# x1 turned before the projection, two q/k units inside it, and all norms in the MLP stage

## What was changed

PE turns x1 right behind the last values, into banks 0 to 2, which the last clip has left; DVE makes x1T (the high part) before the last head output and x1T_lo after it. The projection tiles move to the rotating banks 4 to 7 and stand in JOBS; q/k units 0 and 1 come between the projection tiles 2 and 3. DVE takes the statistics of h2 in two halves, and its eight norm units (`qk_unit`) all stand in the MLP stage, two behind each of the gate/up units 1 to 4; PE brings the norms back behind units 1 and 3 (before: behind q/k unit 6, and behind gate/up unit 1). x2 is turned into banks 2, 3 and 0. On ACT the three tanh stand behind sigmoids 0, 2 and 4 (before: ahead of sigmoid 0, behind 1 and 3), and the first arctan behind 6 (before: 5); the second normalisation's factors come one q/k unit later.

```diff
-        ANGLES_AT = {-1: (1, "tanh"), 1: (2, "tanh"), 3: (3, "tanh"), 5: (1, "atan"), 7: (2, "atan"), 9: (3, "atan")}
+        ANGLES_AT = {0: (1, "tanh"), 2: (2, "tanh"), 4: (3, "tanh"), 6: (1, "atan"), 7: (2, "atan"), 9: (3, "atan")}
...
         MASS_AT = {0: 1, 1: 2, 3: 3}
-        RSTD2_AT = 2
-        BACK_AT = 1
-        K_AT = {1: (4, 5), 2: (6, 7)}
+        RSTD2_AT = 3
+        BACK_AT = {1: 0, 3: 1}
+        K_AT = {1: (0, 1), 2: (2, 3), 3: (4, 5), 4: (6, 7)}
         MASS_U_AT = {5: 0, 6: 1}
...
         LAST_AT = 3
+        QK_FIRST = 2
+        XT_BANKS = {"x1T": (0, 1, 2), "x2T": (2, 3, 0)}
         V_AT = {4: 0, 5: 1, 6: 2, 7: 3}
...
         JOBS = []
-        for s in range(-1, G + 2):
+        for s in range(-1, G):
             if 0 <= s < G:
                 JOBS.append(("pv", s, 0, outT_ready, G, s))
-            if 0 < s <= G:
+            if s > 0:
                 JOBS.append(("out", s - 1, 0, o_ready, G, s - 1))
...
                 JOBS.append(("v", V_AT[s], 1, v_ready, 4, V_AT[s]))
-        JOBS += [("x1T", n, 2, x1T_ready, 3, n) for n in range(3)]
-        JOBS += [("qk", u, 2, raw_ready, 8, u) for u in range(8)]
-        JOBS += [("x2T", n, 0, x2T_ready, 3, n) for n in range(3)]
+        JOBS += [("out", G - 1, 0, o_ready, G, G - 1), ("oT", G - 2, 0, oT_ready, G, G - 2)]
+        JOBS += [("proj", t, 0, h2_ready, NR, t) for t in range(LAST_AT)]
+        JOBS.append(("oT", G - 1, 0, oT_ready, G, G - 1))
+        JOBS += [("qk", u, 2, raw_ready, 8, u) for u in range(QK_FIRST)]
+        JOBS += [("proj", t, 0, h2_ready, NR, t) for t in range(LAST_AT, NR)]
+        JOBS += [("qk", u, 2, raw_ready, 8, u) for u in range(QK_FIRST, 8)]
         JOBS += [("gu", (kind, u), 0, gate_ready if kind == "gate" else hid_ready, UNITS, u)
...
         def _(dve):
-            def moments(h, mv, done):
-                for t in range(NR):
-                    last = dve.bn_stats(stats[:, t, :], h[:, t, :])
+            def stats_of(h, tiles):
+                for t in tiles:
+                    dve.bn_stats(stats[:, t, :], h[:, t, :])
+            def means(mv, done):
                 dve.drain()
...
                 dve.wait_ge(h_loaded, 32 * (g + 1))
-                moments(h_in, mv1, mv1_ready)
-            def moments2(g):
-                dve.wait_ge(h2_ready, NR * (g + 1))
-                moments(h2, mv2, mv2_ready)
-            def turned(xT, xT_lo, stage, tr, high, ready, g):
+                stats_of(h_in, range(NR))
+                means(mv1, mv1_ready)
+            def turned_places(stage):
...
                 both = slice(0, CK)
-                tail = bank(4 + NUMBER[stage, CK] % 4, 4 * P).rearrange("p (c n) -> p c n", c=CK)
-                places = [[(slice(0, 4 * P), bank(4 + NUMBER[stage, n] % 4, 4 * P), n)] for n in range(CK)]
-                places += [[(slice(4 * P, 5 * P), tail[:, :, 0:P], both),
-                            (slice(5 * P, TG), tail[:, :, 2 * P - rest:2 * P], both)]]
-                for n, parts in enumerate(places):
+                banks = XT_BANKS[stage]
+                tail = bank(banks[CK], 4 * P).rearrange("p (c n) -> p c n", c=CK)
+                return [[(slice(0, 4 * P), bank(banks[n], 4 * P), n)] for n in range(CK)] + [
+                    [(slice(4 * P, 5 * P), tail[:, :, 0:P], both),
+                     (slice(5 * P, TG), tail[:, :, 2 * P - rest:2 * P], both)]]
+            def turned_high(xT, stage, tr, high, g):
+                for n, parts in enumerate(turned_places(stage)):
                     dve.wait_ge(tr, g * 3 + n + 1)
...
                     last.then_inc(high, 1)
-                for n, parts in enumerate(places):
+            def turned_low(xT, xT_lo, stage, high, ready, g):
+                for n, parts in enumerate(turned_places(stage)):
                     dve.wait_ge(high, g * 3 + n + 1)
...
                         dve.wait_ge(stored, 32 * it)
-                dve.tensor_tensor(h2[:, t, :], bank(t % 4, C), h_bias[:, t, :], ALU.add).then_inc(h2_ready, 1)
+                dve.tensor_tensor(h2[:, t, :], bank(4 + NUMBER["proj", t] % 4, C), h_bias[:, t, :], ALU.add).then_inc(h2_ready, 1)
...
                         normalise(x1, h_in, mv1, rstd1, mv1_ready, rstd1_ready, it + 2, x1_ready)
+                if proj:
+                    turned_high(x1T, "x1T", x1_tr, x1_high, it + 2)
                 if out_:
                     head_out(it, G - 1)
-                    for t in range(NR):
-                        residual(it, t, before)
                 if proj:
-                    turned(x1T, x1T_lo, "x1T", x1_tr, x1_high, x1T_ready, it + 2)
+                    turned_low(x1T, x1T_lo, "x1T", x1_high, x1T_ready, it + 2)
                 if out_:
-                    moments2(it)
+                    for tiles in (range(LAST_AT), range(LAST_AT, NR)):
+                        for t in tiles:
+                            residual(it, t, before)
+                        dve.wait_ge(h2_ready, NR * it + tiles[-1] + 1)
+                        stats_of(h2, tiles)
+                    means(mv2, mv2_ready)
                     normalise(x2, h2, mv2, rstd2, mv2_ready, rstd2_ready, it, x2_ready)
-                if proj:
-                    for u in range(4):
-                        qk_unit(it + 2, u)
-                if out_:
-                    turned(x2T, x2T_lo, "x2T", x2_tr, x2_high, x2T_ready, it)
+                    turned_high(x2T, "x2T", x2_tr, x2_high, it)
+                    turned_low(x2T, x2T_lo, "x2T", x2_high, x2T_ready, it)
                 for u in range(UNITS):
...
                     pe.wait_ge(unit_ready, 8 * (g + 1))
-                    if 0 in before:
-                        pe.wait_ge(h2_ready, it * NR)
                 else:
...
-            def turn(it, x, ready, stage, tr, g, before, now):
-                for n in range(3):
-                    b = claim(pe, it, before, now, stage, n)
+            def turn(it, x, ready, stage, tr, g, now):
+                if 1 in now:
+                    pe.wait_ge(clip_ready, (it + 2) * 2 * G)
+                for n, b in enumerate(XT_BANKS[stage]):
                     if n == 0:
                         pe.wait_ge(ready, g * NR + 4)
+                    elif stage == "x2T" and b == 0 and 2 in now:
+                        pe.wait_ge(n2_ln, 2 * (it + 2) + 1)
                     if n == 2:
...
                 g = it + 2
-                if k:
-                    pe.wait_ge(unit_ready, g * 8 + 4)
-                elif 0 in now:
-                    pe.wait_ge(h2_ready, (it + 1) * NR)
                 pe.wait_ge(sq_ready, g * 8 + 4 * k + 4)
...
-            def norms_back(it, k):
+            def norms_back(it, k, now):
                 g = it + 2
-                pe.wait_ge(inv_ready, g * 2 + k + 1)
+                if k:
+                    pe.wait_ge(unit_ready, g * 8 + 4)
+                else:
+                    pe.wait_ge(inv_ready, g * 2 + 2)
+                    if 0 in now:
+                        pe.wait_ge(x2T_ready, 3 * it + 3)
                 for i in range(4):
...
-            def project(it, t, now):
+            def project(it, t, before, now):
+                b = claim(pe, it, before, now, "proj", t)
                 pe.wait_ge(oT_ready, it * G + -(-(ROWS[t] + P) // S))
-                if t >= 4:
-                    pe.wait_ge(h2_ready, it * NR + t - 3)
-                elif t == 0 and 1 in now:
-                    pe.wait_ge(clip_ready, (it + 2) * 2 * G)
                 for c in range(CK):
-                    last = pe.matmul(bank(t % 4, C), oT[:, c, ROWS[t]:ROWS[t] + P], w.out[:, c, :],
+                    last = pe.matmul(bank(b, C), oT[:, c, ROWS[t]:ROWS[t] + P], w.out[:, c, :],
                                      start=(c == 0), stop=(c == CK - 1))
...
                         values(it, V_AT[s], before, now)
+                if 2 in now:
+                    turn(it, x1, x1_ready, "x1T", x1_tr, it + 2, now)
                 if 0 in now:
...
                     turn_o(it, G - 2, before, now)
-                    for t in range(NR):
-                        if t == LAST_AT:
-                            turn_o(it, G - 1, before, now)
-                        project(it, t, now)
+                    for t in range(LAST_AT):
+                        project(it, t, before, now)
+                    turn_o(it, G - 1, before, now)
+                for u in range(QK_FIRST if 2 in now else 0):
+                    qk_proj(it, u, before, now)
+                for t in range(LAST_AT, NR if 0 in now else LAST_AT):
+                    project(it, t, before, now)
                 if 2 in now:
-                    turn(it, x1, x1_ready, "x1T", x1_tr, it + 2, before, now)
-                    for u in range(7):
+                    for u in range(QK_FIRST, 8):
                         qk_proj(it, u, before, now)
...
                             head_sums(it, 0, now)
-                    norms_back(it, 0)
-                    qk_proj(it, 7, before, now)
```

(6 more changed lines are left out.)

## The program it belongs to

```python
h = concatenate([tokenizer(x), txt], axis=1)              # (64, 82, 256)
h = h + attn(layernorm(h))
h = h + ffn(layernorm(h))

def attn(x):                                              # 16 heads of 16 features
    q, k, v = split(x @ w_qkv.T + b_qkv)
    q, k = l2norm(q), l2norm(k)                           # per head
    cos = q @ k.T
    score = (1 + arccos(clip(cos))) ** -3.2
    kt = score / (row sums) / (column sums)
    return (kt / kt.sum(-1)) @ v @ w_out.T + b_out

def ffn(x):                                               # 768 hidden features
    return (silu(x @ w_gate.T) * (x @ w_up.T)) @ w_down.T
```

## Where the time went without the edit

| | |
|---|---|
| median of three runs | 1024.8 us (1023.74 to 1031.48) |
| the profiled execution | 1024.9 us, span 1022.5 us |
| PE busy | 814.7 us (80%) |
| ACT busy | 668.4 us (65%) |
| DVE busy | 648.0 us (63%) |
| POOL busy | 349.9 us (34%) |
| chain that ended last, by engine | ACT 31%, PE 27%, DVE 17% |

### Its profile

One profiled execution on the slowest core, in us unless ns is written; L12 is line 12 of the kernel. 1 busy time (PEld: TensorE's weight loads), 2 busy tenths in 40 slices (PEclk: granted clock), 3 DMA queues, 4 the chain that ended last, 5 costly groups with the idle time before them and its releaser, 6 DMA issues.

```text
span 1022.5 us, 17258 instructions
## 1 busy us (share of the span) xinstructions
PE 814.7 (80%) x6962; PEld 657.5 (64%) x6962; DVE 648.0 (63%) x1464; ACT 668.4 (65%) x753; POOL 349.9 (34%) x256
## 2 busy tenths in 40 slices
PE   4979552666378988898899888888988898787797
PEld 3844221555266966786678677766966786586696
DVE  0565643463576687678767777776687677665552
ACT  0212120499996799689778977896799688767210
POOL 3032331256165037205620642265037204700100
PEclk9989765777579999999999999999999998998989
DMA  9730001101001000200100010001000000100000
GB/s 298 280 107 0 1 10 34 62 1 31 1 2 36 28 1 28 63 1 4 56 32 1 28 32 32 2 28 38 26 2 27 32 1 2 46 13 1 28 1 26
DMA packets 23309, 36.84 MB, mean 36 GB/s; under 512 B 1424, under 2 KB 20496, under 8 KB 23104
## 3 DMA queue, kind: packets, MB, share of 16 engines
q1 hardware_dynamic: 21344, 29.40, 8.5%
q0 software_dynamic: 1888, 6.36, 2.0%
HBM read 30.05 MB, written 10.75 MB: 40 GB/s over the span
## 4 chain that ended last, share of the span: by engine, by line
ACT 31%; PE 27%; DVE 17%; issue 4%; POOL 2%; DVEq 1%; DMA 0%; SPq 0%; ACTq 0%
PE ps L1335 11%; ACT scores L990 7%; ACT scores L993 5%; PE ps L1299 5%; DVE key_mass L1149 5%; ACT scores L944 4%; ACT ln_one_plus_cos L943 4%; ACT scores L974 3%; PE ps L1348 3%; PE ps L1390 2%; ACT scores L977 2%; POOL scores L887 2%; DVE stats L1063 2%; ACT L1022 2%; PE ps L1284 1%
## 5 line engine op out<-in xcount | busy, mean ns | idle before, releaser
L887 POOL TENSOR_TENSOR scores<-ln_one_plus_cos,scores 82x1312 f32<-82x1312 f32 x64 | 190.6, 2989 | 58.3 <-ACT scores L944 58.3
L1348 PE MATMUL ps<-w_down,hidden 128*128 128x256 f32 x576 | 148.4, 412 | 22.8 <-DVE h L1140 22.5
L880 POOL TENSOR_TENSOR v_weighted<-v_weighted 82x256 f32<-82x256 f32 x64 | 39.1, 611 | 330.8 <-DVE v_weighted L1152 330.8
L1348 PEld LDWEIGHTS ps<-w_down,hidden 128*128 128x128 f32 x576 | 114.8, 206 | 44.8 <-DVE h L1140 25.0
L1115 DVE TENSOR_SCALAR scores<-ps 82x656 f32<-82x656 f32 x128 | 104.8, 828 | 28.1 <-PE ps L1270 28.1
L1149 DVE TENSOR_REDUCE key_mass<-scores 82x16 f32<-82x1312 f32 x64 | 95.3, 1489 | 21.4 <-ACT scores L993 21.4
L1335 PE MATMUL ps<-x2T,w_gate_up 128*128 128x328 f32 x384 | 93.3, 324 | 7.2 <-DVE sigmoid L1131 4.0
L1335 PE MATMUL ps<-x2T_lo,w_gate_up 128*128 128x328 f32 x384 | 90.7, 318 | 5.8 <-DVE x2T_lo L1093 5.8
L1335 PE MATMUL ps<-x2T,w_gate_up_lo 128*128 128x328 f32 x384 | 90.3, 316 | 0.0
L984 ACT ACTIVATE sigmoid<-ps 128x328 f32<-128x328 f32 x96 | 42.1, 439 | 72.3 <-PE ps L1335 72.0
L1131 DVE TENSOR_TENSOR sigmoid<-ps,sigmoid 128x328 f32<-128x328 f32 x96 | 47.1, 491 | 65.8 <-ACT sigmoid L984 65.8
(11 more groups left out here) (189 smaller groups left out, 1689.0 us busy)
## 6 DMA issues: line engine op xcount, KB each, us to landing
h_in<-tokens SPq DMA_DIRECT2D x8, 640.0 KB, 4.4
h_bias<-tokens SPq DMA_DIRECT2D x8, 640.0 KB, 4.4
out<-h SPq DMA_DIRECT2D x8, 640.0 KB, 3.3
tokens<-in_txt SPq DMA_DIRECT2D x1, 4928.0 KB, 36.7
patches<-in_patches SPq DMA_DIRECT2D x1, 2304.0 KB, 23.7
patches<-in_patches SPq DMA_DIRECT2D x1, 1536.0 KB, 17.0
h_in<-tokens SPq DMA_DIRECT2D x8, 128.0 KB, 4.3
h_bias<-tokens SPq DMA_DIRECT2D x8, 128.0 KB, 4.3
```

Of the source, the lines that this page charges most:

```text
L887: pool.tensor_tensor(sc[0:S, s, :], lnp[0:S, s % 2, :], sc[0:S, s, :], ALU.subtract).then_inc(x_ready, 1)
L1348: last = pe.matmul(bank(b, C), hid[:, k, ROWS[t]:ROWS[t] + P], w.d[:, k, :], start=(k == 0), stop=(k == HK - 1))
```

## On the chip

Change in run time: +0.6%.

The changed kernel took 1033.5 us (median of 7 runs, 1032.5 to 1035.1). The kernel before took 1029.4 us in the seven runs that this is compared with; the ratio is 1.006, 95% interval 1.003 to 1.009: slower, where 1021 us was forecast. The two profiled spans are 1022.5 and 1031.5 us, 9.0 us apart; no trace was taken of a run of the kernel before near 1030.

A forecast was written before the change was run, and what follows sets the result against it. PE was taken to bound the stretch between scores and MLP. About 4 us saved in six iterations, +3.5 in the first, -1 in the second, -2 at the end: about -3.5 us, giving 1021 us, range 1012 to 1029.

The forecast's parts named there:

- The filling iterations: First two iterations: norms after all q/k units cost 3.5 us in the first; one norm less on PE saves 1 in the second.
- The charge for the first: First iteration: late norms make POOL's q products, 5.9 us, begin about 4 us later with nothing over them: +3.5 us.
- The credit for the second: Second iteration: PE has one norm less before ACT's angles: -1 us.
- The filled gaps: Between scores and MLP: PE's idle times for last oT, x1T and x1T_lo vanish, 1.8 us in each of six iterations.
- The residual on the way to the first q/k unit: First q/k unit takes projection tile 0's bank, whose residual DVE does after x1T_lo: 0.75 us after PE is ready.
- The second head sums: PE's 0.7 us gap before them loses only 0.15 us, since ACT's squares are ready about then too.
- The MLP stage: Four more DVE units and one later ACT angle there raise PE's sigmoid waits from 0.6 to 1.1 us: 0.5 lost.
- Sum of a steady iteration: Iterations 0 to 5: 1.8 + 0.15 - 0.75 - 0.5 = 0.7 us gained in each, about 4 us.
- The last two output groups: At the end: half of the statistics overlaps the projection, -2 us.
- The strongest way to the other side: MLP stage, DVE and ACT fuller, loses 2 us per iteration instead of 0.5: about 1030 us; slower by over 1% 0.07.

## Review

### Why the prediction was wrong

**The main cause.** The changed kernel is slower because of the two iterations that fill the pipeline. From the start of iteration -2 to ACT's table load ahead of the powers of iteration -1 it takes 101.2 us, the kernel before 92.5. These 8.7 us are nearly the whole difference of 9.0 us between the two profiled spans. With the q/k units of these two iterations in four banks in turn the stretch took 97.1 us, and with their norms also placed as before, 92.53 us. So two causes make up the 8.7 us: a bank used twice in a row, and the norms behind all q/k units. They overlap in part: the bank alone costs 5.9 us (98.4 us with the norms alone put back) and the norms alone 4.55, and undone first the bank gives back 4.15 and the norms 2.8.

By stretches, forecast and measured: the six steady iterations 4 us shorter and 1.6 us longer; the filling stretch 2.5 and 8.7 us longer; the last two output groups 2 and 0.1 us shorter. The measured sum of 10.2 us less 1.2, by which the tokenizer ended earlier in the profiled run, is the 9.0 us. So of the 13.7 us between the forecast of 3.5 us less and these 10.2 us more, 6.2 lie in the filling iterations and 5.6 in the steady ones: the first make the kernel slower, and the second take away what was to pay for them.

**The filling iterations: the step that failed.** The prediction charged 3.5 us to the first of them for the late norms and credited 1 us to the second, 2.5 in sum, and measured were 8.7. The charge for the first was right: with the banks in turn and the norms late POOL's 5.6 us of q products began 4.0 us later, counted from the start of iteration -2, as forecast, and the first table load in the steps of iteration -1 came 3.0 us later, for 3.5. The credit for the second had the wrong sign: behind that load the late norms cost 1.5 us more instead of 1 us less. There PE's last three q/k units ran at a granted clock of 0.54 in 241.6 to 246.7 us, against 1.00 over the same units with the norms put back too; that this made the 1.5 us is not shown. The bank chain was put at nothing, without a reason: the prediction speaks of the banks only for a steady iteration. There three projection tiles stand between the q/k units 1 and 2, and no wait comes of it; in the iterations without an output group the tiles are absent and unit 2 claims the bank that unit 1 has just filled. PE waited 1.05 us for it in iteration -2 and 3.1 us in -1, where ACT still had logarithms to do, while the kernel before let PE go on into further banks. The time lost is not simply these waits, though their sum happens to be 4.15 too: up to the first table load in the steps of iteration -1, where PE waited 1.05 us, the chain costs 2.3 us with the norms put back and 2.4 with them late. The Trainium skill, "Perfetto Trace Analysis", section "Matmuls", advises to rotate independent groups of matmuls through different PSUM banks so that the reading of one overlaps the next; the trace agrees, and the 4.15 us, or 5.9 without the late norms, are what it cost here that the rotation no longer held in two iterations.

**The filled gaps: right.** Three waits of PE, for the last oT, x1T and x1T_lo, 1.8 us per iteration, were to vanish, and they did. With the rest put back (norms, order of the angles, banks of the filling iterations) the usual period was 94.0 us against 95.8 and the kernel took 1009.5 us, 1.7% less than before.

**The residual on the way to the first q/k unit: right mechanism, 0.4 us instead of 0.75.**

**The second head sums: wrong sign.** The wait before them was to shrink by 0.15 us and grew from 0.7 to 1.2. With the norms' matmuls no longer standing between two q/k units, PE outruns ACT, which has two passes over each unit and also the first norms, and the sums wait for ACT's last square. The prediction had the squares ready at about the same time; in the order before PE first spent 0.8 us on the norms, and with the norms alone put back the wait was 0.7 us again.

**The MLP stage: mis-sized.** It was to lose 0.5 us net and grew from 26.5 to 28.95 us, 2.45 more. Part of that, 0.83 us, is the norms' matmuls, which only moved from the part before. Two waits that the profile lists add 1.0: 0.6 us for DVE's first four units, which must be done before PE brings the second norms back, and 1.0 instead of 0.6 for sigmoids. Of the remaining 0.6 us, 0.5 is in the gate/up matmuls themselves (their three groups on the page add up to 278.3 us over the eight groups, 274.3 before); why they take longer wasn't tried. With the angles alone put back the stage took 28.15 us and the period 95.1 instead of 95.9, with the norms alone put back 27.27 and 95.6. The two don't add: both put back (with the banks) gave 94.0, 1.9 less, where the single runs promise 1.1. Most of the gap is a clock effect in the run with the norms alone put back, whose steady iterations all had one down tile 0.95 us slower (5.49 us against 4.54, last section). The angle ahead of the first sigmoid used time in which ACT had nothing else (without it ACT stands idle for 2.8 us before the first sigmoid); behind it, it delays the next sigmoid.

**Sum of a steady iteration.** Forecast 0.7 us shorter, measured 0.1 us longer (95.9 against 95.8): 1.8 gained, 0.4 + 0.5 + 0.6 + 0.4 = 1.9 given back in four waits. They are the first q/k unit for the residual, the second head sums, the second norms brought back, and the sigmoids.

**The last two output groups: nothing in sum.** Half of the statistics ahead of the last tiles was to bring 2 us. The seventh period is 0.2 us longer (89.0 against 88.8) and the rest to the end 0.35 us shorter. Within the seventh period the part ahead of the MLP stage did shorten, from 59.25 to 57.3 us, and the MLP stage grew from 29.55 to 31.7; with the gaps alone filled they took 57.5 and 29.5 us. What the two halves of the statistics did of this was not tried alone.

The strongest way to the other side had been put into the steady MLP stage, with 2 us lost per iteration, at 1030 us. Without the norms' matmuls that stage did lose 1.6 us, so this came nearly true; but the gaps filled ahead of it were worth 1.8 us, and what made the kernel slower was the filling iterations.

### What to carry to other kernels

Walk through a changed job list once for every kind of iteration, with the absent jobs taken out: a round of banks that is sound in the steady state can put two neighbours into one bank where a stage is missing. In a pipeline of eight groups, 8.7 us lost once in filling weigh as much as 1.1 us in each iteration. When several moves are made to pay for one another, time each alone and all undone but one: here the move that filled the gaps was worth 1.8 us per iteration by itself, and the two that came with it took it back.

### What the runs showed of the hardware

One tile shows what TensorE's clock can cost. The fourth down tile of the steps follows 2.6 us in which PE has nothing to do. At the full granted clock such a tile takes 2.8 us; behind that idle time it took 4.54 us in a steady iteration of the changed kernel, and 4.29 or 5.49 us in others, with the same wait of 2.6 us ahead of it. Granted clock while it ran, the window of the tile in the kernel with the norms alone put back, and then in the one with the gaps alone filled (length of the window, busy time of PE, PEld, DVE, ACT and POOL with instructions, granted clock, DMA share, GB/s):

```profile
474.11:479.60 5.49, 5.49 (x16) 3.95 (x20) 4.63 (x17) 4.10 (x7) 3.39 (x3) 0.51 0.00 0
```

```profile
466.64:470.93 4.29, 4.29 (x16) 3.31 (x20) 4.15 (x17) 2.89 (x6) 3.33 (x2) 0.66 0.00 0
```

0.51 is the lower of its two levels (1.2 GHz of 2.4) for the whole tile, 0.66 a return to the upper one within it. The Trainium skill, "TensorE: Matmul & The Clock Gate", Part 1, says that the clock follows how busy the engine has been lately and falls to half when idle; the trace agrees, with the lower level coming at or behind the 2.6 us without work. What was not expected is that the same instructions with the same idle time differ by up to 1.2 us. The moment of the fall differs: in the tile of 5.49 us the granted clock was already 0.73 over the idle time and 0.50 from the tile's start, in that of 4.29 us 0.91 over the idle time, and in the one of 4.54 us it was 1.00 over the idle time and over the first 0.4 us of the tile, and then fell to 0.50. It explains the 1.35 us by which the stretch before the MLP stage grew when the norms alone were put back: 0.83 for their matmuls, 0.95 for this tile (5.49 against 4.54), less 0.5 for the shorter wait before the second head sums (0.7 against 1.2), 1.3 in all. The tile of 5.49 us also stands in the single long period of the changed kernel, 96.8 instead of 95.9 us, and in the long ones of the other kernels (97.0, and 95.0 and 95.1 instead of 94.0):

```profile
380.75 5.49 PE L1362 MATMUL ps<-w_down,hidden 128*128 128x256 f32 x12 [2.61 <-DVE h L1150]
```

Differences of about 1 us in a period of this kernel can be the clock's alone. What decides when the clock falls wasn't tried.
